# Biases written as feature 0's row, a Gram matrix from two products, and a new order of loads, norm and first projection tiles

### Which function is being tuned?

```python
def _layernorm(x, axis=-1, eps=1e-05):
    m = jnp.mean(x, axis=axis, keepdims=True)
    v = jnp.var(x, axis=axis, keepdims=True)
    return (x - m) / jnp.sqrt(v + eps)
...
    xn = _layernorm(x, axis=-1)
...
    q = jnp.einsum('bsd,ed->bse', x, Wq) + bq
    k = jnp.einsum('bsd,ed->bse', x, Wk) + bk
    v = jnp.einsum('bsd,ed->bse', x, Wv) + bv
    qn = _layer_norm(q)
    kn = _layer_norm(k)
    scores = jnp.einsum('bse,bte->bst', qn, kn) / jnp.sqrt(jnp.float32(D))
    attn = jax.nn.sigmoid(scores - jnp.log(jnp.float32(S)))
    out = jnp.einsum('bst,bte->bse', attn, v)
    proj = jnp.einsum('bsd,ed->bse', out, Wo) + bo
    return proj * layerscale
...
    x = x + s * g
    xn = _layernorm(x, axis=-1)
...
    scores = jnp.einsum('btd,nd->btn', q, k)
    norm = jnp.linalg.norm(scores, axis=-1, keepdims=True)
    gated = jax.nn.gelu(scores / norm * sqrt_n, approximate=False)
    return jnp.einsum('btn,no->bto', gated, v)
```

### What does the change do?

- **Biases.** Normed rows sum to zero over the features, so feature 0 is minus the sum of the others. `take_first` subtracts the weights' column of feature 0 from the other columns, and the row of feature 0 in xT is overwritten by ones (`bias_row`, on GpSimd, for each batch once routing and shared experts have read it). The weights' row for feature 0 then carries the bias: bq and bk are written to wqkT's row 0, bv to column 0 of Wv ahead of the join with Wo. bias3, biasz, ones_x, bvt, bvc, the slot 8 products, and the two bias products per tile are gone.
- **Gram.** The matrix is symmetrical, so low by high is high by low transposed. `gram_part` now makes a sum of high by high and one of high by low; ScalarE copies the latter to float16, and six products with an identity add it and its transpose.
- **Loads and norm.** Chunk 2 of x is loaded ahead of Wq, chunk 3 and bv ahead of the shared weights; x_moments(3) moves ahead of the low parts of chunk 0; ve is made by GpSimd; Wv's high part moves from slot 3 to slot 5.
- **First projection tiles.** VectorE's moments of tiles 0 and 1, and ScalarE's high parts of their values, stand ahead of the last shared rows. Scatters start at tile 4 instead of tile 2, 16 of them beside the projection instead of 20.
- **Gram's surroundings.** Every second chunk of batch 1's attention rows goes to xr, so norm_x1(1) needn't wait for its store, and moves ahead; `gated(2)` waits for the low parts of chunk 0; the first transposes of chunk 1 stand ahead of feed-forward instead of in its first step.

```diff
-            load_x_all(2)
+            load_x_all(3)
...
-                pe.matmul(s_bank[i % 4][:, :], ones_x[:, :], biasz[:, 0:2 * D], start=True, stop=False)
+                if isinstance(t, int) and t == 0:
+                    pe.wait_ge(ones_row, 2 * b + 2)
                 for n, (k, (x, y)) in enumerate([(k, p) for k in range(KC) for p in THREE]):
                     mm = pe.matmul(s_bank[i % 4][:, :], xT[x][:, k, bass.ds(b * S + t * P, P)], wqkT[y][:, k, :],
-                                   start=False, stop=(n == 5))
+                                   start=(n == 0), stop=(n == 5))
...
-                pe.matmul(v_ps, ones_x[:, :], biasz[:, 2 * D:3 * D], start=True, stop=False)
...
+            def bias_row(b):
+
+                pool.wait_ge(rt_mm, NCH)
+                pool.wait_ge(shx["gu"], at(SX // B * (b + 1) - 1))
+                for h in range(2):
+                    pool.memset(xT[h][0:1, 0, b * S:(b + 1) * S], 0.0 if h else X_S).then_inc(ones_row, 1)
+            by(pool, SX, 4, shared_lo, pauses={SX // B: lambda: bias_row(0)})
...
-            beside = [0, 0] + [1 if t < 4 or t % 2 else 2 for t in range(2, S // P)]
+
+            beside = [0] * 4 + [2 - t % 2 if t < 12 else 1 for t in range(4, S // P)]
...
+
+            pool.wait_ge(q4["l1"], at(1))
             gated(2)
...
+            def take_first(w):
+
+                for t in range(KC):
+                    ins = dve.tensor_scalar(w[:, t, 1:D], w[:, t, 1:D], w[:, t, 0:1], None, ALU.subtract)
+                return ins
...
+                low(wqkT[1][0:1, 0, :], bqk[:, :], WQK_S, wqkT[0][0:1, 0, :], w_lo)
...
+            for c in range(1, 3):
+                x_moments(c, lambda: shifts(c - 1, (c - 1) % 2, ln, 2))
+            dve.wait_ge(ld["qk"], 16 * 2)
+            for w in (st_wq, st_wk):
+                take_first(w).then_inc(less_first, 1)
+            x_moments(3)
...
-                gate(dve, before)
-                if b == 1:
+                if b == 0:
+
+                    dve.wait_ge(shx["lo"], at(SX - 1))
+                    dve.wait_ge(shx["dn"], at(2 * (NCH - 2) + 1))
+                else:
+                    gate(dve, before)
...
+                if b == 0:
+                    gate(dve, before)
                 shift_qk(0, 0)
...
+            for y, ps in ((1, cross_ps), (0, gram_ps)):
+                gram_part(ps, y, [m for m in range(NB // P) if m % KN < 2], True, False)
             pe.wait_ge(late_out, len(late))
             for b in range(2):
                 turn_x(0, b, s_bank[2 + b])
-            gram_part([m for m in range(NB // P) if m % KN >= 2], False, True).then_inc(gram_mm, 1)
+            others = [m for m in range(NB // P) if m % KN >= 2]
+            gram_part(cross_ps, 1, others, False, True).then_inc(gram_mm, 1)
+            gram_part(gram_ps, 0, others, False, False)
+            pe.wait_ge(gram_hi, 1)
+            for k in range(KC):
+                pe.matmul(gram_ps[:, k, :], ident_m[:, :], cross_m[:, k, :], start=False, stop=False,
+                          skip_group_check=True)
+                for n in range(KC):
+                    mm = pe.matmul(gram_ps[:, k, n * P:(n + 1) * P], cross_m[:, n, k * P:(k + 1) * P], ident_m[:, :],
+                                   start=False, stop=(k == KC - 1 and n == KC - 1), skip_group_check=True)
+            mm.then_inc(gram_mm, 1)
             for j in range(2):
                 first(ff_mix, 0, j, None, rows_turned)
+
+            turn_x(1, 0, s_bank[3])
...
+            norm_x1(1)
             sigmoid_step(S // CW, 2)
+            act.activation(ident_m[:, :], ident[:, :], ACT.Copy, scale=MIX_S)
+            act.wait_ge(gram_mm, 1)
+            copy(cross_m[:, :, :], cross_ps, 1.0 / MIX_S, gram_hi)
 
             act.activation(thr[:, 0:1], onesf[:, 0:1], ACT.Gelu)
-            act.wait_ge(at_mix[1].stored[1], at_mix[1].st(S // CW // 2))
-            norm_x1(1)
-            act.wait_ge(gram_mm, 1)
+            act.wait_ge(gram_mm, 2)
```

146 lines of the change are left out of this document (66 added, 80 removed).

### What did one profiled run look like?

One profiled execution on the slowest core, in us unless ns is written; L12 is line 12 of the kernel. 1 busy time (PEld: TensorE's weight loads), 2 busy tenths in 40 slices (PEclk: granted clock), 3 DMA queues, 4 the chain that ended last, 5 costly groups with the idle time before them and its releaser, 6 DMA issues.

```text
span 1256.6 us, 26657 instructions
## 1 busy us (share of the span) xinstructions
PE 1213.6 (97%) x8985; PEld 868.5 (69%) x8986; DVE 892.8 (71%) x1913; ACT 555.5 (44%) x1044; POOL 426.0 (34%) x391
## 2 busy tenths in 40 slices
PE   4899999999999999999999999999999999999998
PEld 3556667676688888866666667777766666666665
DVE  7897867565467766668899888999755455545554
ACT  6534643333266666656333334766632222222221
POOL 3332777776309180045777761231000000000000
PEclk9899999999999999999999999999999999999999
DMA  9898323333288666521566556442111011101100
GB/s 288 262 391 328 98 102 110 130 123 121 85 261 263 193 192 192 183 89 45 149 200 203 166 184 231 134 135 68 66 54 51 1 51 51 51 0 50 51 18 17
DMA packets 134063, 169.22 MB, mean 135 GB/s; under 512 B 12197, under 2 KB 121914, under 8 KB 131674
## 3 DMA queue, kind: packets, MB, share of 16 engines
q1 hardware_dynamic: 117386, 130.21, 31.7%
q0 software_dynamic: 12368, 33.70, 8.4%
q10 hardware_dynamic: 4224, 4.19, 1.0%
HBM read 84.18 MB, written 83.89 MB: 134 GB/s over the span
## 4 chain that ended last, share of the span: by engine, by line
PE 82%; DVE 7%; issue 5%; POOL 3%; ACT 2%; DMA 2%; SPq 0%; DVEq 0%; POOLq 0%; ACTq 0%
PE bank L1191 28%; PE sums L1238 24%; PE bank L1117 8%; PE sums L1205 5%; PE sums L1127 4%; PE bank L1097 3%; PE bank L1034 2%; PE sums L1366 2%; PE sums L1050 1%; POOL xg_d L821 1%; PE sums L1040 1%; DVE reg_e L2088 1%; PE sums L1069 1%; PE bank L1160 1%; PE bank L1059 1%
## 5 line engine op out<-in xcount | busy, mean ns | idle before, releaser
L2098 DVE TENSOR_SCALAR reg_w<-reg_w 128x512 f16<-128x512 f32 x320 | 146.8, 459 | 218.9 <-ACT reg_w L1590 218.5
L1238 PE MATMUL sums<-reg_v,reg_w 128*128 128x256 f16 x2304 | 282.4, 273 | 0.0
L1238 PEld LDWEIGHTS sums<-reg_v,reg_w 128*128 128x128 f16 x2304 | 225.4, 98 | 66.1
L1768 DVE SCALAR_TENSOR_TENSOR reg_w<-reg_w 128x512 f16<-128x512 f32 x320 | 223.1, 697 | 11.0
L1191 PE MATMUL bank<-reg_qk 128*128 128x512 f16 (+1 forms) x768 | 186.6, 379 | 0.0
L1191 PE MATMUL bank<-reg_qk,kbT 128*128 128x512 f16 (+1 forms) x768 | 186.6, 379 | 0.0
L1590 ACT ACTIVATE reg_w<-bank 128x512 f32<-128x512 f32 x128 | 76.5, 597 | 245.1 <-PE bank L1191 244.9
L1590 ACT ACTIVATE reg_w<-bank,nlogs 128x512 f32<-128x512 f32 x128 | 88.0, 688 | 179.2 <-PE bank L1191 172.8
L844 POOL DMA_INDIRECT reg_e<-yg_d,slot_i x128 | 131.0, 1023 | 46.5 <-issue 34.1
L839 POOL DMA_INDIRECT xg_d<-xr,icol x108 | 108.8, 1008 | 48.4 <-issue 26.4
L1191 PEld LDWEIGHTS bank<-reg_qk,kbT 128*128 128x128 f16 x768 | 75.1, 98 | 63.3
(11 more groups left out here) (242 smaller groups left out, 1739.8 us busy)
## 6 DMA issues: line engine op xcount, KB each, us to landing
xg_d<-kbT SPq DMA_DIRECT2D x18, 1024.0 KB, 5.5
xin<-xg_d SPq DMA_DIRECT2D x72, 256.0 KB, 2.8
yg_d<-xr SPq DMA_DIRECT2D x72, 256.0 KB, 2.2
reg_qk<-in_L_attn_x_dram SPq DMA_DIRECT2D x8, 512.0 KB, 8.2
sh_d<-xin SPq DMA_DIRECT2D x16, 256.0 KB, 3.2
xr<-xn_d SPq DMA_DIRECT2D x32, 128.0 KB, 2.1
reg_e<-sh_d SPq DMA_DIRECT2D x32, 128.0 KB, 2.7
moe_d<-reg_e SPq DMA_DIRECT2D x32, 128.0 KB, 2.0
```

Of the source, the lines that this page charges most:

```text
L1238: mm = pe.matmul(a_bank[2 * i + q // 2][:, (q % 2) * D:(q % 2 + 1) * D], part[:, j % 4, q * P:(q + 1) * P], m.second(y, j), start=(j == 0 ...
L1768: ins = dve.scalar_tensor_tensor(out=out_ap, in0=in_ap, scalar=scale, in1=hi_ap, op0=ALU.mult, op1=ALU.subtract)
L2098: dve.tensor_scalar(ah[:, j % 4, :], att[:, j % 2, :], m.split, None, ALU.mult).then_inc(m.hi_done, 1)
```

### How fast was the old version?

| | |
|---|---|
| Median of 3 runs | 1259.47 us (1258.23 to 1260.47) |
| The profiled execution | 1259.82 us, its span 1256.6 us |
| TensorE busy | 1213.6 us (97%) |
| VectorE busy | 892.8 us (71%) |
| ScalarE busy | 555.5 us (44%) |
| GpSimd busy | 426.0 us (34%) |
| Chain that ended last, by engine | TensorE 82%, VectorE 7%, issue 5%, GpSimd 3%, ScalarE 2%, DMA 2% |

### What happened to the run time?

The edit saved 1.1% of the run time.

The change takes 1245.61 us, the median of five runs (1243.86 to 1246.51); the kernel before, on the same chip, 1258.75 (1257.63 to 1260.47). The ratio is 0.989, 95% interval 0.9877 to 0.9904: 13.1 us faster. The prediction said 1246.6 and 1243.3 to 1251.2. The profiled execution of the changed kernel took 1246.29 us with a span of 1244.6, 12.0 under the span of before.

A forecast was written before the change was run, and what follows sets the result against it. The limit differs by stage: VectorE to 120 us, GpSimd in the first projection, TensorE in the second and, with waits for VectorE and ScalarE, at Gram. 5.65 + 4.0 + 3.4 = 13.05 us gave 1246.6 us, range 1243.3 to 1251.2.

The forecast's parts named there:

- Loads, norm, shared: 1.6 us: Stage to 120 us: norm ends some 1.2 us earlier, bias operations give 0.35; 1.6 us in all, bounds 0 and 2.5.
- First scatter at 128.8, behind half of xr's shift: First projection: xr's landing moves by half of 1.6 us, so the first scatter starts at 128.8, not 129.4.
- Pairs at 5.57 less the idle 0.35: First projection: GpSimd paces four pairs of tiles at 5.57 us less its idle 0.35, so 5.2 us each.
- Four more scatters behind, 6.10 per group, a wait of 2.05: Scatters behind the first projection: four more, 6.10 us per group, make TensorE wait 2.05 us for the slots.
- Rival 1: Scatters behind the projection under 5.6 us a group, no slot wait, attention's 7.7 us survive: 1244.6 us; chance 0.10.
- rival 4: Scatters at 6.3 us a group, slots 5.6 us later, routed experts gain nothing: 1252.3 us; chance 0.04.
- Routed experts 5.65 earlier: Start of routed experts: attention's 7.7 us less the 2.05 slot wait, 5.65 us earlier; bounds 3.5 and 7.7.
- Second projection 4.0: Second projection: without bias products tiles fall from 2.71 us to 2.48, 4.0 us in sum; bounds 3.0 and 5.3.
- Rival 2: Projections: TensorE's part is hidden, tiles stay near 2.65 us, second gives 1.8, first 2 less: 1250.8 us; chance 0.14.
- Gram 3.4: In front of feed-forward: fewer Gram products and a shorter ScalarE path give 3.4 us; bounds 2.0 and 4.0.
- rival 3: GpSimd's bias-row memsets, counted as nothing in the forecast, hold VectorE's long routing operation: 1247.7 us; chance 0.05.
- rival 5: Shared-expert stage: TensorE stays at its 1.2 GHz clock, up to 1278.6 us if all 76 us stay low; chance 0.03.

The follow-up runs named there:

- x4: Changed kernel with one more product for queries and keys and one for values in each tile of the second projection: 1250.34 us, ratio 0.9926.
- x14: The changed kernel itself, unedited, measured again in the third group: 1246.96 us against 1259.77 for the kernel before, ratio 0.989.
- x12: Changed kernel with direct slot numbers and one scatter beside each of tiles 4 to 15, but chunks 2 and 3 loaded where they were before: 1243.74 us.
- x6_late_moments: Changed kernel with VectorE's first two tiles of moments back behind the last shared rows: 1253.37 us, ratio 0.993.
- x9_gram96: Changed kernel with the 96 Gram products of before, without scaled identity, copy of the cross part and six joining products: 1255.2 us, ratio 0.9942.
- x5: Changed kernel with two extra TensorE products per tile in the first projection: 1254.35 us, ratio 0.9939.
- x3: Changed kernel with slot numbers straight from the routing's array and all 32 scatter groups behind the first projection: 1240.98 us, ratio 0.9854.
- x11: Changed kernel with slot numbers straight from the routing's array and one scatter beside each of tiles 4 to 15: 1241.34 us, ratio 0.986.
- x1_direct: Changed kernel with the 28 scatter groups behind the first projection taking slot numbers straight from the routing's array, without a copy: 1243.24 us, ratio 0.9874.
- x2_before_direct: Kernel before the change, with its scatter groups taking slot numbers straight from the routing's array: 1258.61 us against 1258.91, ratio 0.9999.
- x7: Changed kernel with GpSimd's product for chunk 2 no longer waiting for the first low part, so beside VectorE's multiplication: 1255.02 us, ratio 0.9944.

### Why was the prediction right, and where its steps were not?

The mechanism held: attention came earlier, a new wait for the slots took part of it back, and the second projection and the Gram stage gave what TensorE no longer had to do. That the total is only 1 us off is in part luck. The stages gave 12.1 us in the traces (4.73, 3.63 and 3.78) for 13.05 forecast; the medians gave 13.1, and the 1 us between is the spread of executions. In the first half two errors met: attention came 8.42 us earlier instead of 7.7, and 3.69 were taken back instead of 2.05. By its own steps:

- *Loads, norm, shared: 1.6 us.* The execution shows 2.97 (first shared product at 44.83, not 46.2): the last norm piece gave 2.75 instead of 1.2, and only 0.22 came from the bias operations. But ten profiles that share the change's norm code have 44.83 to 47.51 with a middle of 46.05, against 47.80 and 46.57 with the code of before. So the usual gain is nearer 1, as far as two profiles of before tell, and this execution was a lucky one. The luck hardly reached the total: x4 and x14 start the shared experts 2.7 and 1.9 us later and the second gate products at 341.12 and 340.30, against 340.96: they wait less for the slots, and their scatter groups took 6.08 us instead of 6.18. The reordered loads are likely what pays for the added subtractions (x12).
- *First scatter at 128.8, behind half of xr's shift.* Wrong: 126.52. The landing moved with the whole stage, from 128.43 to 125.47, and not by half of a smaller shift; the scatter 0.98 us behind it would start at 126.45. The rstd of tile 4 allows 126.52, so both hold it, within 0.1 us. In x6_late_moments it is the rstd that holds, 1.87 us later; in x9_gram96 the chain of waits goes through the landing (at 126.34, the scatter 0.99 us behind it):

```profile
119.62 6.72 DMA xr<-xn_d
...
127.33 0.25 POOL xg_d L829
```

- *Pairs at 5.57 less the idle 0.35.* Wrong: 5.54, and the 0.35 is still there. With TensorE's products put back (x5) the time from first scatter to last rstd is the same to 0.02, so the idle piece is not TensorE's. What shortens a pair is one scatter less (x3, x11: 2.2 us over four pairs).
- *Last rstd at 156.2, a tail at VectorE's 2.5.* 155.31 and 2.42.
- *Four more scatters behind, 6.10 per group, a wait of 2.05.* Right in mechanism, small in size: 6.18 per group and 3.21. The 0.08 us more per group are 2.2 us over 28 groups. x1_direct shows that the wait is the scatters', x2_before_direct that it is new. Rival 1 (no wait) falls. It was also the term that varies most: at the 6.36 per group of x9_gram96 it is 8.45 us. That is rival 4's mechanism, given 0.04; of the seven profiles with this loop of 28 groups, five show a wait of 3.2 us or more and three of them 4.8 to 8.45, so it deserved more than that.
- *Routed experts 5.65 earlier.* 4.73. Of this 0.3 us was lost behind the wait, in TensorE's first products after it, which the forecast did not count.
- *Second projection 4.0.* 3.63, and 3.82 by x4_more_second. Tiles of 2.48 as said. Rival 2 falls.
- *Gram 3.4.* 3.78. The mixing products started at 759.96, 7.86 after the first product, for 7.8 said; x9 gives the joined product 3.0, for 3.0 said; x7 gives 2.0 for keeping GpSimd's product off VectorE's multiplication.
- *Memsets at nothing (rival 3).* They took 3.54 us together, from 79.84 on. VectorE's operation of 128x4096 began at 81.91 inside the second one and took 2.28 us, as it did before with no memset near. The Trainium skill ("SBUF — State Buffer", section "SBUF: two separate sides") limits the lock, for an operation of VectorE with two inputs in SBUF, to a GpSimd operation that reads SBUF, and a memset reads nothing: the trace agrees with that reading, and with the lock itself in x7_gated_free, where the multiplication of 1.29 us takes 3.32 beside a product of 2.35. So the prediction took the wrong operation for the one that its rule endangers. The second pair of memsets, behind the scatters, does meet one, in seven of the twelve profiles with memsets of this kind, though not in the change's own. Timelines of GpSimd and VectorE in x1_direct:

```profile
303.63 3.81 POOL L824 MEMSET reg_x<- 1x2048 f16 x2
...
304.08 1.63 DVE L2123 TENSOR_SCALAR reg_w<-reg_w 128x512 f16<-128x512 f32 x1 [0.69 <-ACT reg_w L1620]
305.75 0.69 DVE L1793 SCALAR_TENSOR_TENSOR reg_w<-reg_w 128x512 f16<-128x512 f32 x1
306.69 1.04 DVE L2123 TENSOR_SCALAR reg_w<-reg_w 128x512 f16<-128x512 f32 x1 [0.25 <-ACT reg_w L1620]
```

  The median of L2123 is 0.43 us; beside a memset it takes 1.63 and 1.04, while the operation between them, which has two inputs, keeps its 0.69. So rival 3's mechanism exists. It cost nothing in attention, where TensorE shows no wait from 300 to 312 us, and zero was right by where the memsets fell.
- *TensorE stays low (rival 5).* Not for 76 us, but the clock is low at the first gate products in four of ten profiles, for 1.4 to 2.1 us. Whether the change brings this about is not shown (two profiles of before, none low). The prediction's argument against it, that the same gate products stand in front, did not hold: they are what runs at the low level. The Trainium skill ("TensorE: Matmul & The Clock Gate", section "Part 1: The HAM clock gate") says that the point at which the clock changes differs from run to run of one kernel; these ten profiles agree, as far as they share their code.

### What carries over to other kernels?

When a stage is pulled forward, look for the other chain that ends at the same place. Here GpSimd's scatters had 3.85 us to spare, and attention moved by 8.4; the difference was waited out, and moving work from beside the stage to behind it made it longer. A queue of 128 equal steps is worth a look at each step's own idle time: a copy that cost 0.27 us and a wait of 0.81 for it, once per group, were more than the whole of the cap. A wait at a place where TensorE is the bound can cost more than its length: after 5.91 us of it TensorE ran at 1.2 GHz and lost another 1.9. Filling work that goes away (the bias operations at 43 to 47 us) can uncover a wait for another engine, here 3.60 us for ScalarE, so it is worth less than its own time. And one profile of a stage is a sample: with the same norm code the first shared product came anywhere within 2.7 us.

### What did the runs show of the hardware?

- An indirect scatter holds GpSimd mostly for 0.96 us, some for up to 1.48, and how many are long differs between executions of the same loop: of some 114 issued between 155 and 341 us, 4 took over 1.3 us in the profile of before, 11 in that of the change, 19 in x9_gram96. The idle time between them stayed at 50 us in all three. The mean rose from 1029 ns in the change to 1066 in x9_gram96; with the copies (7.6 and 8.7 us) that is the 5 us by which the loop grew. What makes them long is open. Groups of GpSimd's instructions from 157 to 340 us, of the change and then of x9_gram96:

```profile
L848 POOL DMA_INDIRECT xg_d<-xr,icol x112 | 115.2, 1029 | 50.1 <-issue 27.3 <-POOL icol L843 22.8
L843 POOL COPY icol<-slot_i 128x4 int32<-128x4 int32 x28 | 7.6, 272 | 0.1
```
```profile
L848 POOL DMA_INDIRECT xg_d<-xr,icol x112 | 119.4, 1066 | 50.0 <-issue 27.2 <-POOL icol L843 22.8
L843 POOL COPY icol<-slot_i 128x4 int32<-128x4 int32 x28 | 8.7, 310 | 0.1
```

- Taking the scatter's indices from a strided column of the routing's array costs nothing against a fresh dense copy: 0.96 us each way (x1_direct), and the wait of 0.81 us per group for the copy is saved.
- A memset of one partition with 2048 numbers of 16 bits takes 1.79 us, as long as one of 128 partitions with 2048 of 32 bits.
- TensorE's transposes of the first slots took 1.04 us after no wait, 1.29 and 1.36 after waits of 0.58 and 3.21 us with the granted clock at 1.00, and 1.94 after 8.45, when it had fallen to 0.54.
- A TENSOR_SCALAR of VectorE from 128x512 f32 to f16 takes 0.43 us and up to 1.98 beside a memset of GpSimd (x3_direct_all_behind; 1.63 in x1_direct); a TENSOR_TENSOR of 128x4096 f16 takes 2.28 with a memset beside it and without.
